# First cross query projections between the last row's values, output product and last transposes; rows turned two per slot

### Which function is being tuned?

```python
x = x + self_attention(layernorm(x))                    # 32 heads of 16, 8 key/value heads, rotary, causal
x = x + cross_attention(layernorm(x), ctx_4096, mask)   # 32 heads of 128, 8 key/value heads, rotary by pos_BxS2
x = x + ffn(layernorm(x))                               # router of 64 experts, top 8, mix of expert biases

# inside cross_attention
q = (query @ Wq).reshape(nb, q_len, H, D).transpose(0, 2, 1, 3)
q = q * cos + _rotate_half(q) * sin
scores = jnp.einsum('bhqd,bhkd->bhqk', q, k) / jnp.sqrt(jnp.float32(D))
scores = jnp.where(mask == 0, jnp.float32(-1000000000.0), scores)
x = jnp.einsum('bhqk,bhkd->bhqd', jax.nn.softmax(scores, axis=-1), v)
return x.transpose(0, 2, 1, 3).reshape(nb, q_len, H * D) @ Wo
```

### What was edited?

On TensorE, pieces 0 to 3 move. Piece 0 stands after the last slot and ahead of the last values, piece 1 between the transposes of row 6 and the output product, pieces 2 and 3 behind the output product, with the transposes of row 7 in the middle of piece 3. The three last slots each turn two rows (0 and 1, 2 and 3, 4 and 5) where they turned one, two and two; rows alternate between two banks, and the wait of row 1 for the low part of row 0 goes. VectorE, ScalarE and GpSimd lists follow. The mask and the first keys and values are fetched once the last values are made and the keys stored, no longer after the last residual sum. On VectorE the mask's bias moves from piece 0 to piece 3, and the low part of the first group's values from piece 3 to piece 5, ahead of the rotation of piece 6.

```diff
@@ -233,8 +233,8 @@
 
-        TURN_ROWS = {5: (0,), 6: (1, 2), 7: (3, 4)}
-        TURN_BANK = [7, 7, 5, 7, 5, 7, 5, 6]
+        TURN_ROWS = {5: (0, 1), 6: (2, 3), 7: (4, 5)}
+        TURN_BANK = [7, 5, 7, 5, 7, 5, 7, 6]
         TABLE_ROWS = {5: (0, 2), 6: (2, 4), 7: (4, 6)}
...
@@ -382,9 +382,9 @@
 
-            sp.wait_ge(x1_ready, ONE + NB)
+            sp.wait_ge(av_done, ONE + SLOTS)
+            sp.dma_start(maski, mask.rearrange("b q k -> q b k")).then_inc(mask_in, 16)
             sp.wait_ge(kv_stored, STORE_ONE + 32 * NB)
-            sp.dma_start(maski, mask.rearrange("b q k -> q b k")).then_inc(mask_in, 16)
             sp.dma_start(k_g[:, 0, :], k_dram[0]).then_inc(kv_in, 16)
...
@@ -507,20 +507,21 @@
 
-            pool.wait_ge(x1_ready, ONE + NB)
-
             def rotary_sum(m, half, head, i):
...
 
-            for m in range(LEAD):
+            pool.wait_ge(kv_stored, STORE_ONE + 32 * NB)
+            for m in range(3):
+                rotary_sum(m, *PIECES[m], m % 2)
+            pool.wait_ge(x1_ready, ONE + NB)
+            for m in range(3, LEAD):
                 rotary_sum(m, *PIECES[m], m % 2)
...
                     normalise(m - 4, CROSS0 + m - 4, CROSS0 + m - 5)
-                if m >= 3:
-                    split_low(0, 0, GH + m - 3)
+                split_low(0, 0, GH + m - 3)
 
...
@@ -748,31 +749,30 @@
                     act.wait_ge(kx_ps, ONE + 2 * NB)
+                if u == 7:
+                    load_table(ACT.Sqrt)
                 if u in TABLE_ROWS:
...
                     take_table(*TABLE_ROWS[u])
-                    for b in TURN_ROWS[u][1:]:
-                        take_xn2T(b)
+                    take_xn2T(TURN_ROWS[u][1])
                 if u >= GH:
...
             take_table(6, 8)
-            take_xn2T(5)
             take_xn2T(6)
-            load_table(ACT.Sqrt)
             spread_of(NB - 1, NB, 2 * NB)
             load_table(ACT.Exp)
+            take_xn2T(NB - 1)
 
...
                 split_high(0, 0, u, True)
-            take_xn2T(NB - 1)
             values_high(0, 0)
-            for u in range(GH + 2, 8):
-                split_high(0, 0, u, True)
-            for u in range(2):
-                exponentials(u, CROSS0 + u, CROSS0 + u - 1)
+            exponentials(0, CROSS0, CROSS0 - 1)
+            split_high(0, 0, GH + 2, True)
+            exponentials(1, CROSS0 + 1, CROSS0)
+            split_high(0, 0, GH + 3, True)
 
...
@@ -1066,14 +1066,8 @@
                         low_xn2T(b)
-                        norm2(b + 2)
-            low_xn2T(5)
-            low_xn2T(6)
-            add_attention(NB - 1)
-            summed_statistics(NB - 1)
-            dve.wait_ge(kv_stored, STORE_ONE + 32 * NB)
-            dve.wait_ge(tab_ready, NB // 2)
-
+                        if b + 2 < NB - 1:
+                            norm2(b + 2)
             def rotate_piece(m, half, i, summed):
...
@@ -1085,20 +1079,26 @@
 
+            dve.wait_ge(tab_ready, 2)
+            rotate_piece(0, PIECES[0][0], 0, 0)
+            low_xn2T(6)
+            rotate_piece(1, PIECES[1][0], 1, 0)
+            add_attention(NB - 1)
+            summed_statistics(NB - 1)
+            invert_spread(4, NB - 1, NB)
+            norm2(NB - 1)
+            rotate_piece(2, PIECES[2][0], 0, 1)
+            low_xn2T(NB - 1)
+            dve.wait_ge(tab_ready, NB // 2)
+
             def values_low(g, i):
...
 
-            for m in range(LEAD):
-                rotate_piece(m, PIECES[m][0], m % 2, max(m - 1, 0))
-                if m == 1:
-                    invert_spread(4, NB - 1, NB)
-                    norm2(NB - 1)
-                    low_xn2T(NB - 1)
+            for m in range(3, LEAD):
+                rotate_piece(m, PIECES[m][0], m % 2, m - 1)
                 if m == 3:
-                    values_low(0, 0)
-                if m == 0:
                     dve.wait_ge(mask_in, 16)
...
@@ -1106,6 +1106,8 @@
                     invert_sums(u, CROSS0 + u)
+                if m == 5:
+                    values_low(0, 0)
 
...
@@ -1460,10 +1462,8 @@
                 if b == 1:
-                    pe.wait_ge(xn2T_ls, 1)
-                if b == 2:
                     pe.wait_ge(vx_ready, ONE + 2 * NB)
-                if 3 <= b < NB - 1:
+                if 2 <= b < NB - 1:
                     pe.wait_ge(xn2T_ls, b - 1)
...
@@ -1482,6 +1482,18 @@
                 last.then_inc(tab_ps, 1)
+
+            def make_piece(m, g, half, head, i, rotated, part=range(EC)):
+
+
+                pe.wait_ge(ring_l, ONE + g * 8 + head + 1)
+                pe.wait_ge(rope_ab, ONE + rotated)
+                t = slice(half * HALF_TOK, (half + 1) * HALF_TOK)
+                last = product3(bank[i][:], [(wq_h[:, head, c, :], wq_l[:, head, c, :], xn2T_h[:, c, t],
+                                              xn2T_l[:, c, t]) for c in part],
+                                first=(part[0] == 0), final=(part[-1] == EC - 1))
+                if part[-1] == EC - 1:
+                    last.then_inc(qp_done, 1)
 
...
@@ -1501,33 +1513,22 @@
                     turn_tables(*TABLE_ROWS[u])
-                    for b in TURN_ROWS[u][1:]:
-                        turn_xn2(b)
+                    turn_xn2(TURN_ROWS[u][1])
 
...
                 last_row_slot(u)
+            pe.wait_ge(xn2T_ls, NB // 2)
+            pe.wait_ge(masked, ONE + 2 * SLOTS)
+            make_piece(0, 0, *PIECES[0], 0, 0)
             values(SLOTS - 2)
             turn_tables(6, 8)
-            turn_xn2(5)
             turn_xn2(6)
+            make_piece(1, 0, *PIECES[1], 1, 0)
             self_output(NB - 1)
-
-
-            pe.wait_ge(x1_ready, ONE + NB)
-            pe.wait_ge(tab_ready, NB // 2)
-            pe.wait_ge(xn2T_ls, NB // 2)
-
-            def make_piece(m, g, half, head, i, rotated, part=range(EC)):
-
-
-                pe.wait_ge(ring_l, ONE + g * 8 + head + 1)
-                pe.wait_ge(rope_ab, ONE + rotated)
-                t = slice(half * HALF_TOK, (half + 1) * HALF_TOK)
-                last = product3(bank[i][:], [(wq_h[:, head, c, :], wq_l[:, head, c, :], xn2T_h[:, c, t],
-                                              xn2T_l[:, c, t]) for c in part],
-                                first=(part[0] == 0), final=(part[-1] == EC - 1))
-                if part[-1] == EC - 1:
-                    last.then_inc(qp_done, 1)
+            make_piece(2, 0, *PIECES[2], 0, 1)
+            make_piece(3, 0, *PIECES[3], 1, 2, range(0, 2))
+            turn_xn2(NB - 1)
+            make_piece(3, 0, *PIECES[3], 1, 2, range(2, EC))
 
...
@@ -1539,13 +1540,11 @@
 
-            for m in range(LEAD):
-                if m == 3:
-                    turn_xn2(NB - 1)
+            for m in range(GH, LEAD):
                 if m == GH:
...
                     pe.wait_ge(xn2T_ls, NB)
-                make_piece(m, 0, *PIECES[m], m % 2, max(m - 1, 0))
+                make_piece(m, 0, *PIECES[m], m % 2, m - 1)
                 if m in (4, 5):
...
```

### What does the profiler show before the change?

One profiled execution on the slowest core, in us unless ns is written; L12 is line 12 of the kernel. 1 busy time (PEld: TensorE's weight loads), 2 busy tenths in 40 slices (PEclk: granted clock), 3 DMA queues, 4 the chain that ended last, 5 costly groups with the idle time before them and its releaser, 6 DMA issues.

```text
span 839.7 us, 14856 instructions
## 1 busy us (share of the span) xinstructions
PE 778.9 (93%) x4440; PEld 635.9 (76%) x4440; DVE 553.6 (66%) x1995; ACT 433.9 (52%) x1456; POOL 379.5 (45%) x431
## 2 busy tenths in 40 slices
PE   7667899999989878999999999999999999999997
PEld 6555677777777665788888888888888888888773
DVE  5373646646645567776777777677676776777787
ACT  4455576676666693344453454443444444444642
POOL 5363444444434342755455554455454554454200
PEclk9778999999999999999999999999999999999998
DMA  9653233233233013311211211211212112000002
GB/s 328 138 165 105 81 105 105 73 108 104 73 107 99 32 50 126 114 38 30 86 38 38 88 32 33 89 39 62 62 30 89 38 39 87 28 13 15 1 1 101
DMA packets 64702, 62.75 MB, mean 75 GB/s; under 512 B 4688, under 2 KB 50912, under 8 KB 64624
## 3 DMA queue, kind: packets, MB, share of 16 engines
q1 hardware_dynamic: 64144, 60.67, 23.7%
q0 software_dynamic: 480, 1.14, 0.5%
HBM read 46.06 MB, written 15.73 MB: 74 GB/s over the span
## 4 chain that ended last, share of the span: by engine, by line
PE 71%; DVE 9%; ACT 6%; DMA 6%; SPq 4%; issue 3%; POOL 0%; ACTq 0%; DVEq 0%
PE bank L1271 9%; PE bank L1273 9%; PE bank L1272 9%; PE bank L1598 7%; PE bank L1602 7%; PE bank L1599 7%; PE bank L1538 7%; PE bank L1279 4%; ACT exps L582 3%; PE bank L1385 3%; DMA q_stack<-q_split 3%; SPq L317 3%; PE bank L1631 2%; PE bank L1629 2%; PE bank L1628 2%
## 5 line engine op out<-in xcount | busy, mean ns | idle before, releaser
L450 POOL TENSOR_TENSOR probs<-exps,rsums 128x256 f32<-128x256 f32 x256 | 163.6, 653 | 179.9 <-DVE rsums L886 176.0
L582 ACT ACTIVATE exps<-neg_scores,neg_max 128x128 f32<-128x128 f32 x512 | 199.3, 393 | 36.8 <-DVE neg_max L878 36.0
L799 ACT CAST pT_h<-bank 128x512 fp32r<-128x512 f32 x64 | 37.3, 583 | 136.9 <-PE bank L1279 136.9
L1271 PE MATMUL bank<-xn2T_l,wq_h 128*128 128x512 f32 x256 | 105.3, 412 | 1.5 <-DVE X L956 0.8
L1598 PE MATMUL bank<-wo_l,oT_h 128*128 128x512 f32 x256 | 100.4, 392 | 0.3 <-issue 0.3
L1273 PE MATMUL bank<-xn2T_h,wq_l 128*128 128x512 f32 x256 | 100.1, 391 | 0.0
L1272 PE MATMUL bank<-xn2T_h,wq_h 128*128 128x512 f32 x256 | 99.9, 390 | 0.0
L1599 PE MATMUL bank<-wo_h,oT_h 128*128 128x512 f32 x256 | 99.7, 389 | 0.0
L582 ACT ACTIVATION_READ_ACCUMULATOR exps<-neg_scores,neg_max 128x1 f32 x512 | 97.5, 190 | 0.0
L803 ACT CAST oT_h<-bank 128x512 fp32r<-128x512 f32 x64 | 37.6, 587 | 114.8 <-PE bank L1631 114.8
L515 POOL TENSOR_TENSOR Q<-ra,rb 128x512 f32<-128x512 f32 x64 | 83.8, 1310 | 17.9 <-DVE rb L1086 17.9
(11 more groups left out here) (169 smaller groups left out, 1695.0 us busy)
## 6 DMA issues: line engine op xcount, KB each, us to landing
ring<-in_L_xattn_Wq SPq DMA_DIRECT2D x32, 256.0 KB, 2.8
ring<-in_L_xattn_Wo SPq DMA_DIRECT2D x32, 256.0 KB, 2.6
q_stack<-q_split SPq DMA_DIRECT2D x48, 128.0 KB, 2.8
k_cross<-kxT SPq DMA_DIRECT2D x8, 512.0 KB, 3.2
v_cross<-vx SPq DMA_DIRECT2D x8, 512.0 KB, 2.9
k_g<-k_cross SPq DMA_DIRECT2D x8, 512.0 KB, 4.0
v_in<-v_cross SPq DMA_DIRECT2D x8, 512.0 KB, 5.4
X<-in_x SPq DMA_DIRECT2D x8, 256.0 KB, 4.9
```

The lines of the kernel that those rows point to most:

```text
L450: nc.gpsimd.tensor_tensor(probs[:, i, h], exps[:, i, h], rsums[:, i, h].unsqueeze(2).to_broadcast([P, UH // 2, P]), ALU.mult)\
L582: last = nc.scalar.activation(exps[:, i, h, :], neg_scores[:, i, h, :], ACT.Exp, bias=neg_max[:, i, h:h + 1], scale=-1.0, accum_out=sums[: ...
L1271: nc.tensor.matmul(ps, a_h, b_l, start=(first and t == 0), stop=False)
```

### How fast was the old version?

| what | before |
|---|---|
| median of 3 runs (lowest to highest) | 837.69 us (836.19 to 841.72) |
| the profiled execution's own time; its span | 841.66 us; 839.7 us |
| granted TensorE clock, mean | 0.971 of full speed |
| TensorE matmuls busy | 778.9 us (93%) |
| VectorE busy | 553.6 us (66%) |
| ScalarE busy | 433.9 us (52%) |
| GpSimd busy | 379.5 us (45%) |
| chain that ended last: TensorE, VectorE, ScalarE, DMA | 71%, 9%, 6%, 6% |

### What was predicted before the run?

The prediction took latency to be the bound where self-attention hands over to cross-attention, with TensorE idle there. Its terms, -3.5 - 0.6 + 1.2 = -2.9 us, gave 834.8 us, range 831.8 to 838.6 us.

### What happened to the run time?

The kernel needs nearly the same time, 0.46% less.

The kernel after took 836.77 us (median of 22 runs, 833.28 to 840.96) against 841.15 us for the kernel before in the same 22 rounds (836.19 to 844.35). The ratio is 0.9954 with a 95% interval of 0.994 to 0.9968: 3.9 us faster, between 2.7 and 5.0 us, by 841.15 x (1 - ratio). Single runs of one kernel lie up to 8 us apart, so the medians alone would say little; the interval is clear of 1. Ratios are of fast runs; the one run on record that was slow is among the nine of the kernel with the low values put back (844.68 us).

What follows compares the result with a forecast made beforehand.

Steps and rivals of the forecast that it cites:

- within 1%: Whole kernel: time within 1% (8.4 us) of before, chance 0.94; faster by over 1% 0.04, slower 0.02.
- the cover for row 6's norm: TensorE at row 6's transposes: piece 0 covers the 1.31 us wait, one of four waits shrinking together to about 0.8 us.
- the 0.6 us for row 1: TensorE at row 1's transposes: some 0.6 us of the 2.12 us wait goes with its wait for row 0's low part.
- the wait for the fourth summed Q: TensorE at the first cross scores: the 1.53 us wait stays, since the scores need four rotated pieces as before.
- Waits hidden by the moved pieces: TensorE at the handover to cross-attention: four waits, 4.30 us together, shrink to about 0.8 us, a gain of 3.5 us.
- The charge for the low values: VectorE: the 1.23 us subtraction moves ahead of piece 6's rotation and the low part of the probabilities, charged in full.
- the term for the rows: TensorE at row 1's transposes: some 0.6 us gained as the wait for row 0's low part goes.
- The other side named in the prediction: ScalarE's copies and row 7's norm are delayed; all 4.1 us returns as waits, 1.2 us remains: 838.9 us, no chance given.

### Why the prediction came out as it did

The prediction was 834.8 us against 837.69 us, 2.9 us faster, with 831.8 to 838.6 us as the range and "within 1%" at 0.94. Measured were 836.77 us and a ratio of 0.9954 (0.994 to 0.9968), 3.9 us faster. Direction, range and likeliest case held. In the sum, the cover for row 6's norm and the 0.6 us for row 1 did not come, and the wait for the fourth summed Q, held fixed, fell.

**The main cause** is that TensorE no longer waits for the last row's chain of residual sum, statistics, norm and low part. Two things do this together. The first piece no longer waits for the residual sum, so pieces run while it is computed. And VectorE makes row 7's norm directly behind the statistics: it starts 2.47 us behind the start of the residual sum and takes 0.55 us, where before it started 9.20 us behind it, after two rotations and the mask's bias, and took 1.40 us beside a sum of GpSimd. Before, three pieces already stood between the output product and row 7's transposes; what was missing was the norm, not the matmuls.

The numbers that show it: with only the rows turned two per slot, the kernel is at 0.9992 of before (0.9972 to 1.0011) and the handover (from the transposes of the probabilities in the last row's slot 5 to the first product with the low part of the probabilities in group 0) takes 48.35 us, against 48.60 us before and 45.25 us after. With all pieces still behind the output product, but without TensorE's wait for the residual sum and with VectorE's norm ahead of the rotations, the handover takes 46.08 us and the ratio is 0.9969 (0.995 to 0.9988): 2.27 of the 3.10 us between 48.35 and 45.25 us. The matmuls ahead of row 7 are needed as well: with its transposes right behind the output product, ahead of piece 2, TensorE waits 3.20 us for the norm and then loses 1.59 us in piece 2 at half clock, the stretch from row 5's transposes to the first product with the low probabilities grows from 33.68 to 38.64 us, and the kernel is at 1.0018 of before (1.0 to 1.0036). No run separates the dropped wait for the residual sum from the earlier norm.

- **Waits hidden by the moved pieces: too small in size, and the mechanism half told.** The prediction let four waits (1.31 us for row 6's norm, 0.78 us for the residual sum, 1.48 us for row 7's norm, 0.73 us for a rotation) shrink to 0.8 us. The last three went to nothing. It put this down to pieces over the chain and did not name VectorE's new order; with the old one, row 7 had waited although three pieces stood ahead of it. The wait for the fourth summed Q, which it held fixed, fell from 1.53 to 1.17 us: beside the low values GpSimd's sum took 2.30 us, and with them moved away 1.70 us. Compared with the kernel that only turns the rows two per slot, the first cross scores start 37.07 - 32.85 = 4.22 us sooner behind the start of the handover; the waits in brackets give 3.36 us of it (0.78 + 1.50 + 0.75, and 0.33 of the wait for Q), and the short delays of the next point about 0.83 us.
- **Row 6's norm: a step that failed.** The prediction had piece 0 cover it. With two rows per slot the same wait stands at row 5, in front of piece 0 (1.42 us), and no piece covers it; it is as long in the kernel without any moved piece. What pieces 0 and 1 ahead of the output product hide is something else, short delays of 0.1 to 0.4 us ahead of the rotary tables, row 6 and the output product (for the last the trace names ScalarE's copy of the attention output): with the output product ahead of them the kernel's handover is 0.83 us longer.
- **Row 1's wait, 0.6 us: did not come.** It waited 2.12 us for a low part and now waits 1.93 us for ScalarE's copy of the cross values, and row 3 waits 0.87 us for its norm. All that the turned rows brought is 0.25 us of the handover, or 0.7 us by time with an interval that holds zero. The half clock that the one trace of before shows from 305.9 to 309.3 us makes this comparison of traces uncertain. In the timed gain it is a small part: averaged over runs the granted clock was 0.9734 of full speed before and 0.9745 after, and within either kernel's runs 0.001 less of clock goes with 0.5 us more, so some 0.6 us of the 3.9 us, by this estimate.
- **The charge for the low values, 1.2 us: right in size.** From the first scores to the first product with the low probabilities the kernel takes 12.40 us after and 11.30 us before, 1.10 us more. That the low values alone cost it is not shown: with them put back ahead of the fifth rotation, next to the mask's bias, that stretch is still 12.32 us in the trace and the first scores wait longer, 1.67 us, while by time that kernel (0.9934, 0.991 to 0.9959) can't be told from the one after.

Summed, the prediction had 3.5 + 0.6 - 1.2 = 2.9 us and the traces have 4.45 - 1.10 = 3.35 us. That they are so close is partly luck: the term for the rows, which did not come, made up for the short count of the rest. The other side named in the prediction, VectorE's two rotations ahead of the residual sum delaying row 7's norm, did not happen: VectorE waits 1.34 us for the output product behind the second rotation, and starts the norm 2.47 us behind the residual sum's start.

### What carries over to other kernels?

When a serial chain on other engines (sum, statistics, norm, transpose) stands between two long runs of matmuls, look first at where its steps stand in the list of their own engine: here the norm came 9.20 us behind the residual sum's start, and 2.47 us once nothing stood ahead of it. Then look for matmuls of the next stage whose inputs are ready, drop waits that they don't need, and put enough of them ahead of the chain's last consumer: over the wait of 3.20 us there now lie 4.5 us, from the start of piece 2 to the transposes of row 7. Judge such a move by the waits it leaves in the timeline, since a wait in front of the moved work only changes its place. For an effect of half a per cent, compare marks that bracket the change in both traces; here the spans differed by 8.2 us, of which 3.35 us belonged to the change.

### What did the runs show of the hardware?

**VectorE and GpSimd slow each other, and only in some operations.** The norm of a row on VectorE, 128x512 from SBUF to SBUF, took 0.53 to 0.55 us by itself and 1.50 us when GpSimd's subtraction for the weights (1.26 us) had started just ahead of it; TensorE's wait of 1.42 us at row 5 ends with that norm. Timeline of GpSimd of the kernel after:

```profile
305.93 1.26 POOL L502 TENSOR_TENSOR wq_l<-ring,wq_h 128x512 fp32r<-128x512 f32 x1 [2.27 <-ACT wq_h L725]
...
323.90 1.29 POOL L513 TENSOR_TENSOR Q<-ra,rb 128x512 f32<-128x512 f32 x1 [5.09 <-DVE rb L1080]
327.05 1.70 POOL L513 TENSOR_TENSOR Q<-ra,rb 128x512 f32<-128x512 f32 x1 [1.86 <-DVE rb L1080]
```

The subtraction for the weights (wq_l) at 305.93 runs beside the norm of row 5, which VectorE starts at 305.98 and holds for 1.50 us. The sum for Q takes 1.29 us beside a low part and a rotation, each with one operand in PSUM (323.90), and 1.70 us when the bias runs beside it (327.05); beside low values and bias it took 2.23 us, and the bias itself rose from 0.69 to 1.75 us. In each of these pairs the operation that started later is the one that took longer: the norm (305.98 behind 305.93), the sum beside the bias (327.05 behind 326.94), the sum beside the low values (332.98 behind 332.87), the bias beside that sum (334.01). The other was no longer for it, though the last sum had itself been lengthened by the low values. The Trainium skill (GPSIMD Engine Reference, section Specifications) says that GpSimd's SBUF interfaces are shared with VectorE, with contention for VectorE instructions in a 2-port mode or with two SBUF inputs. The traces agree: the low values have two SBUF inputs, and beside them GpSimd's sum took 2.30 us before, while the tensor-tensor operations of VectorE that read one operand from PSUM kept their 0.68 or 0.69 us between 290 and 356 us of every trace. The norm and the bias read one operand from SBUF; in which mode they ran, no trace shows.

**The clock of TensorE fell in the slots in four of eight traces.** Granted was 1.00 or a stretch at 0.50. Kernels whose programs are the same up to that place differ in it: the kernel after had no such stretch, and the one with the low values put back, which differs only later, ran at 1.2 GHz from about 304 to 311 us. There row 5's transposes start 12.98 us behind the start of the handover, against 11.57 us: 1.41 us more, with the clock as the only difference that the programs leave. TensorE waits about 2 us for row 1 there in all eight traces, and in four of them the clock fell during that wait or within 1.5 us of its end. In the kernel that waits 3.20 us for row 7's norm it fell again, about 1.4 us behind that wait. The Trainium skill (TensorE: Matmul & The Clock Gate, section What's actually happening) names the same two levels, 1.2 GHz after idling and 2.4 GHz when busy, and says that the point where the clock changes varies from run to run; the traces agree. For these runs it means that a difference of 1 us in one profiled handover proves nothing until the granted clock has been looked at.
